# Mamba layer beside an eight-expert layer: homes for weight pieces, places of masks, register loads, output adds and dummy products

## The chip, the cores and the metric

The kernel runs on one core of one Trainium2 chip. The metric is the device time of one execution in microseconds (us); the median of a few executions is what counts. The engines work in parallel and meet through semaphores: TensorE (PE, with its weight loads as PEld), VectorE (DVE), ScalarE (ACT), GpSimd (POOL) and the queue that starts most transfers, SyncE (SP). Names ending in q (PEldq, SPq) are the instruction sequencers of these engines.

## The reference, cut to what matters

Each row of x is normalised; the result goes through two layers side by side, and both are added to x. All shapes are small: 8 batches of 512 tokens, 128 numbers per token.

```
xn = layernorm(x)                                    # 8 x 512 x 128
# layer 1: a state-space layer in chunks, 4 heads of 64
proj = xn @ W_in; K, Q = rotate(rmsnorm(B) + bias), rotate(rmsnorm(C) + bias)
y = intra-chunk(Q, K, decay, x) + Q . state          # the state passes from chunk to chunk of a batch
attn = (y * silu(z)) @ W_out
# layer 2: every token goes to its 2 best experts of 8
h = gelu(w_up[e] @ xn + b_up[e])                     # 512 hidden numbers
ffn = sum over the 2 chosen e of weight * (w_down[e] @ h + b_down[e])
out = x + attn + ffn
```

## The kernel before

The program is written out by hand for each engine, with a semaphore for each step. It has five stages, and the order in which an engine's instructions stand is the order of the text.

*Projections and small sums* (0 to 93 us): normalisation, projections, routing. Each token learns its two experts (`sidx`), and 39 tiles of 256 rows (`XB`) are laid out, each of one expert.

*First recurrence* (to 230 us): batches 0 to 3, one step for each tile of 128 tokens, t = 0 to 15. A step on DVE is `chunk_head` (bias, then sz, xw, xg and the product `mm`, L1131 to L1146), `rotate` (L1106), the sums y and st, and the gated result yg (L1177). PE turns K and Q (`turn_kq`, L1334), makes scores (L1342), z and x (`zx`, L1261 to L1263), state and output products; out_mm (L1391) comes after the next step's scores. ACT copies between banks, makes the exponentials `exps` (L645) from the masked differences `ee`, and at the end of a step copies the output product to `cs` (L724), after waiting for it. POOL makes the mask of the next step (L439) and, in the same steps, the `send`s: 64 indirect transfers (L445) that put each token's row into the lists of its two experts (`rows_by_expert`), 32 for the first choice and 32 for the second. Sixteen sends (`NEARLY`) stand ahead of the first of these masks. In the last step POOL splits the first weight piece into a high and a low half (L464, L466).

*Experts* (to 374 us). The weights come as eight pieces, 0, 2, 4, 6 of `w_up` and 1, 3, 5, 7 of `w_dn`, two experts in each pair. A piece is loaded in float32 (L286) to a place in `stage`, then ACT makes the high half (`high_part`, L734) and DVE the low half (`low_part`, L1203). There are five places: pieces 3, 5 and 7 share one, 4 and 6 another (`STAGE_OF`, L52), so SP starts loads 5, 6 and 7 between the loads of the row tiles 1 to 4, each after a wait for the low half that frees the place:

```
for n in range(XB):
    load_rows(n % 4, n)
    if n in (1, 2, 3):
        sp.wait_ge(S["wx_lo"], n + 2)
        load_piece(n + 4)
```

For tile n PE runs `up` (12 products, L1408 to L1410) and `down` (18 products, L1427 to L1429); ACT the gelus (L747) and `cross_product` (L763); DVE `split_hidden` (L1215, L1217, twice each) and `results` (L1227); POOL scatters the results by token (L526) to `results_by_token`. The order on PE is down(n), up(n+2), down(n+1), up(n+3). The number of a tile's expert is read into a register (`expert`, L1433) after down(n), for tile n + 3.

*Second recurrence* (batches 4 to 7, t = 16 to 31). POOL first waits until all results are written, then starts the load that adds the first results to x in `acc` (`add_results`, L475; 16 in all, two for each batch, the second waiting until the first has landed), then makes the mask of step 17. In every step DVE adds the output product of the step before to `acc` (`finish`, L1185), waiting for the product and for both adding loads of its batch. Batches 0 to 3 are finished four tiles at a time (`finish_batch`, L1192) at the end of the steps in `FINISH_AT`; SP stores a batch at the steps in `STORE_AT`. ACT copies no output product here (`first == 0`, L722).

*End*: finish of t = 31 and the store of batch 7.

## Time and profile before

| what | value |
|---|---|
| median of 3 runs | 520.54 us (512.37 to 523.37) |
| profiled execution, its own time | 518.63 us |
| its span, first to last instruction | 516.8 us |
| busy share of the span | PE 75%, PEld 62%, DVE 80%, ACT 67%, POOL 48% |
| mean granted clock of TensorE | 0.914 of full speed |

The 1.8 us between span and own time lie before the first and after the last instruction. A row of the timeline gives start, length, engine, source line, operation and, in brackets, how long the engine stood idle before it and what ended that. A granted clock of 1.00 is 2.4 GHz and 0.50 is 1.2 GHz.

### The profile page before, as it was taken

How to read it: one execution, taken by the hardware profiler on the slowest of the kernel's cores; microseconds unless marked ns; L12 is line 12 of the kernel's file. 1: busy time of each engine (PE TensorE's matmuls, PEld its weight loads, DVE VectorE, ACT ScalarE, POOL GpSimd, SP SyncE). 2: the span in 40 equal slices, each digit the busy share in tenths (PEclk: the TensorE clock that was granted, in tenths of full speed). 3: DMA queues.
4: the chain of work that ended last, by engine and by line, in shares of the span. 5: the costliest groups of instructions: out<-in, count | busy, mean ns of one | idle time of the engine just before them, and what ended most of it. 6: DMA issues, size and time to landing. Idle time of an engine off the chain costs nothing.

```text
span 516.8 us, 10492 instructions
## 1 busy us (share of the span) xinstructions
PE 387.0 (75%) x2968; PEld 318.9 (62%) x2968; DVE 413.8 (80%) x990; ACT 347.9 (67%) x1043; POOL 247.6 (48%) x303
## 2 busy tenths in 40 slices
PE   1688197388787788672689999999855787777786
PEld 1466154277676677561568887878644676766765
DVE  5867997678988898956658889889945899979884
ACT  4576465747879887774456777767743758668585
POOL 7254254678627767431246677666635254201000
PEclk9989798768999999988779999999995989889898
DMA  8920060113213211152433333333565675622110
GB/s 236 369 96 1 0 202 8 57 49 109 78 42 118 84 58 39 49 36 66 105 75 85 88 87 90 88 85 84 175 171 84 100 120 93 116 83 61 34 50 22
DMA packets 72982, 46.42 MB, mean 90 GB/s; under 512 B 36464, under 2 KB 62848, under 8 KB 72928
## 3 DMA queue, kind: packets, MB, share of 16 engines
q1 hardware_dynamic: 59584, 31.84, 22.6%
q0 software_dynamic: 13056, 13.65, 12.3%
q8 instruction: 27, 0.44, 0.4%
q10 hardware_dynamic: 288, 0.27, 0.3%
q14 instruction: 27, 0.22, 0.1%
HBM read 23.60 MB, written 17.01 MB: 79 GB/s over the span
## 4 chain that ended last, share of the span: by engine, by line
DVE 37%; PE 28%; ACT 13%; issue 11%; DMA 4%; POOL 4%; SPq 1%; ACTq 0%; DVEq 0%; POOLq 0%
DVE hh L1217 6%; PE bank L1342 5%; DVE hh L1215 4%; PE bank L1427 3%; POOL rows_by_expert L445 3%; PE bank L1334 3%; ACT xc L682 3%; PE bank L1360 2%; PE bank L1391 2%; DVE mm L1146 2%; ACT y L695 2%; DMA x_all<-results_by_token 2%; PE bank L1408 2%; ACT hf L747 2%; ACT kqt L661 2%
## 5 line engine op out<-in xcount | busy, mean ns | idle before, releaser
L526 POOL DMA_INDIRECT results_by_token<-el,shift x70 | 73.3, 1047 | 56.8 <-DVE el L1227 43.7
L747 ACT ACTIVATE hf<-bank,bu 128x256 f32<-128x256 f32 x156 | 62.0, 474 | 25.6 <-PE bank L1410 22.8
L445 POOL DMA_INDIRECT rows_by_expert<-x_all,sidx x64 | 67.5, 1055 | 17.9 <-issue 17.0
L1427 PE MATMUL bank<-proj,hh 128*128 x312 | 60.6, 281 | 6.1 <-DVE hh L1217 5.6
L439 POOL TENSOR_SCALAR_AFFINE_SELECT ee<-el 128x512 f32<-128x512 f32 x32 | 30.5, 953 | 70.4 <-ACT em L645 64.1
L1428 PE MATMUL bank<-proj,hh 128*128 x312 | 57.9, 224 | 0.0
L1217 DVE TENSOR_TENSOR hh<-hf,hh 128x512 f16<-128x512 f32 x78 | 55.3, 709 | 2.7
L1408 PE MATMUL bank<-rp,x_all 128*128 128x256 f16 x156 | 44.1, 282 | 16.5 <-DMA rp<-rows_by_expert 14.0
L1342 PE MATMUL bank<-kqt 128*128 128x128 f32 x264 | 45.0, 324 | 13.9 <-ACT kqt L661 12.7
L1334 PE MATMUL bank<-ident,kq 128*128 128x128 f32 x264 | 37.7, 289 | 21.9 <-DVE kq L1119 21.9
L1342 PEld LDWEIGHTS bank<-kqt 128*128 128x128 f32 x264 | 39.1, 227 | 20.7 <-ACT kqt L661 17.7
L1215 DVE CAST hh<-hf 128x512 f16<-128x512 f32 x78 | 34.5, 442 | 20.2 <-ACT hf L747 19.2
L1103 DVE TENSOR_TENSOR kq<-bcn,rowp 128x512 f32<-128x512 f32 x66 | 45.0, 723 | 4.7 <-ACT bcn L651 4.7
L645 ACT ACTIVATE em<-ee,nell 128x128 f32<-128x128 f32 x132 | 42.4, 400 | 5.7 <-POOL ee L439 5.7
L1334 PEld LDWEIGHTS bank<-ident,kq 128*128 128x128 f32 x264 | 30.6, 149 | 25.0 <-DVE kq L1119 24.9
L1377 PEld LDWEIGHTS bank<-xg,mm 128*128 128x128 f32 x256 | 34.9, 200 | 16.6 <-DVE mm L1146 12.1
L1409 PE MATMUL bank<-rp,x_all 128*128 128x256 f16 x156 | 43.8, 281 | 0.0
L1410 PE MATMUL bank<-rp,x_all 128*128 128x256 f16 x156 | 43.7, 280 | 0.0
L1377 PE MATMUL bank<-xg,mm 128*128 128x64 f32 x256 | 34.0, 278 | 10.4 <-DVE mm L1146 10.4
L1427 PEld LDWEIGHTS bank<-proj,hh 128*128 128x128 f16 x312 | 31.3, 100 | 15.8 <-issue 11.8
L475 POOL DMA_DIRECT2D x_all<-results_by_token x16 | 21.1, 1519 | 39.7 <-DMA x_all<-results_by_token 31.7
L661 ACT COPY kqt<-bank 128x512 f32<-128x512 f32 x33 | 19.4, 587 | 29.7 <-PE bank L1334 29.7
(286 smaller groups left out, 1112.3 us busy)
## 6 DMA issues: line engine op xcount, KB each, us to landing
el<-ell_rows SPq DMA_DIRECT2D x36, 256.0 KB, 3.8
rows_by_expert<-cs SPq DMA_DIRECT2D x1, 5280.0 KB, 19.0
x_all<-x SPq DMA_DIRECT2D x16, 256.0 KB, 5.4
x_all<-results_by_token POOLq DMA_DIRECT2D x16, 256.0 KB, 5.2
out<-cs SPq DMA_DIRECT2D x8, 256.0 KB, 3.0
cs<-w_dn SPq DMA_DIRECT2D x3, 512.0 KB, 4.3
rp<-rows_by_expert SPq DMA_TRANSPOSE x78
results_by_token<-el,shift POOLq DMA_INDIRECT x70
```

Of the source, the lines that this page charges most:

```text
L445: pool.indirect_dma_start(xg32, bass.IndirectOffsetOnAxis(ap=sidx[:, 2 * t + k:2 * t + k + 1], axis=0), rows32[:, t, :], None).then_inc(sc ...
L526: pool.indirect_dma_start(yt_dram, bass.IndirectOffsetOnAxis(ap=yidx[:, 2 * n + t:2 * n + t + 1], axis=0), result_home(n, t), None).then_i ...
L747: g = sc.activation(hf[:, half, c * RB:(c + 1) * RB], up_banks[par][half][:, c * RB:(c + 1) * RB], ACT.Gelu, bias=bu[:, 2 * half + c:][:, ...
L1103: s = v.tensor_tensor(k4[:, q], bcn[:, q * P:(q + 1) * P].unsqueeze(1).to_broadcast([P, NH, P]), b4[:, q], ALU.add)
L1215: v.tensor_copy(h, f).then_inc(S["h_hi"], 1)
L1217: v.tensor_tensor(l, f, h, ALU.subtract).then_inc(S["h_lo"], 1)
L1334: m = te.transpose(bank[2 + q][:, h * P:(h + 1) * P], kq[:, par, (q * NH + h) * P:(q * NH + h + 1) * P], ident[:, :])
L1342: m = te.matmul(bank[4][:, h * P:(h + 1) * P], kqt[:, 0, h * P:(h + 1) * P], kqt[:, 1, h * P:(h + 1) * P], start=True, stop=True)
L1377: m = te.matmul(bank[5][:, c], mm[:, h * P:(h + 1) * P], xg[:, par, c], start=True, stop=True)
L1408: te.matmul(ps, w_hi, xgt[:, r, 0, :], start=True, stop=False)
L1427: te.matmul(ps, h, w[:, bass.ds(e2, 2 * P)], start=(c == 0), stop=False)
L1428: te.matmul(ps[:, 0:P], l, w[:, bass.ds(e2, P)], start=False, stop=False)
```

## The change

Six edits. (1) Each weight piece has a place of its own: piece 5 in `kq[:, 1]`, 6 in the first half of `xh`, 7 in that of `xl`, and SP starts loads 6, 7, 4 and 5 ahead of all row tiles. (2) PE waits for the weights only at the first tile that needs a piece, and reads the expert's register after the first three products of `up`, no longer before them. (3) POOL's first mask comes ahead of the sends, the sends end a step earlier, so does the split of piece 0; the mask of step 17 stands ahead of the last tile's scatters. (4) Adding loads start a step later for the second of each batch. (5) In the second recurrence ACT copies the output product for t = 16 to 27 too; DVE's `finish` is left for t = 28 to 31, and batches 4, 5 and 6 join `finish_batch`. (6) PE makes 23 products that nobody reads around the first turn and scores.

```diff
-FINISH_AT = {22: 0, 24: 1, 26: 2, 28: 3}
-STORE_AT = {21: 4, 23: 0, 25: 1, 26: 5, 27: 2, 29: 3, 30: 6}
+FINISH_AT = {21: 4, 23: 5, 24: 0, 26: 1, 27: 2, 28: 6, 29: 3}
+STORE_AT = {22: 4, 24: 5, 25: 0, 27: 1, 28: 2, 29: 6, 30: 3}
-STAGE_OF = (0, 1, 2, 3, 4, 3, 4, 3)
+        stage += [by_chunk(a) for a in (kq[:, 1, :], xh[:, 0:2048].bitcast(F32), xl[:, 0:2048].bitcast(F32))]
...
# SP, ahead of the rows
+            sp.wait_ge(S["zx_mm"], half)
+            for n in (6, 7):
+                load_piece(n)
             sp.wait_ge(S["kq_ready"], half)
             load_piece(4)
+            sp.wait_ge(S["kq_tr"], half)
+            load_piece(5)
...
                 load_rows(n % 4, n)
-                if n in (1, 2, 3):
-                    sp.wait_ge(S["wx_lo"], n + 2)
-                    load_piece(n + 4)
...
# POOL, first recurrence
-            send(0, 0, NEARLY)
-            recurrence(0, BP1, send_some)
+            for n in range(BP1 * TB):
+                mask_next(n)
+                send_some(n)
...
# POOL, last tile's scatters
+                if n == XB - 1:
+                    mask_next(BP1 * TB)
                 pool.wait_ge(S["y_copied"], n + 3)
...
# POOL, second recurrence
-                    add_results(X_ORDER[m], 1)
-                if m + 1 < B:
-                    add_results(X_ORDER[m + 1], 0)
+                    add_results(X_ORDER[m], 0)
+                if 1 <= m < B + 1:
+                    add_results(X_ORDER[m - 1], 1)
...
# ACT
-                    if first == 0:
+                    if i < B - 1:
                         act.wait_ge(S["out_mm"], nxt)
...
# DVE
-                if t > BP1 * TB:
+                if t > (B - 1) * TB:
                     finish(t - 1)
...
-                dve.wait_ge(S["out_copied"], BP1 * TB + 1)
+                dve.wait_ge(S["out_copied"], max(i + 1, BP1) * TB + 1)
...
# PE
+            def keep_busy(n):
+                for _ in range(n):
+                    te.matmul(bank[1][:, :], xh[:, 0:P], wh[:, 0:512], start=True, stop=True)
...
             zx(slice(0, P))
+            keep_busy(8)
+            pe.wait_ge(S["kq_biased"], 2)
+            keep_busy(6)
             turn_kq(0, 0)
+            keep_busy(4)
             scores(0)
+            keep_busy(5)
...
                 for c in range(UC):
+                    if ahead is not None and c == 1:
+                        es.append(expert(ahead))
```

On POOL at the start of the first recurrence, before: the sends stand ahead of the first mask (AFFINE_SELECT) of this stretch.

```order
76 L486 IOTA upper_t 128x78 [waits theta_mm]
77 L445 DMA rows_by_expert<-x_all,sidx 10240x132 [waits row_words,xg_zeroed,sidx_made]
78 L445 DMA rows_by_expert<-x_all,sidx 10240x132 x15
79 L439 AFFINE_SELECT ee<-el 128x512 [waits el_in1,e_exp]
80 L445 DMA rows_by_expert<-x_all,sidx 10240x132 x3
```

The same place of POOL now:

```order
76 L489 IOTA upper_t 128x78 [waits theta_mm]
77 L437 AFFINE_SELECT ee<-el 128x512 [waits e_exp,row_words,el_in1,xg_zeroed,sidx_made]
78 L442 DMA rows_by_expert<-x_all,sidx 10240x132 x12
79 L437 AFFINE_SELECT ee<-el 128x512 [waits el_in2,e_exp]
80 L442 DMA rows_by_expert<-x_all,sidx 10240x132 x4
```

The mask has moved ahead of 16 sends; 12 follow it, and 4 each of the next masks.

On POOL between the experts and the second recurrence, before: two scatters of the last tile (L526), an adding load (L475), then the mask of step 17.

```order
204 L526 DMA results_by_token<-cs,shift 18176x128 [waits y_copied]
205 L526 DMA results_by_token<-cs,shift 18176x128
206 L475 DMA x_all<-results_by_token 128x4x128 [waits y_out3,y_out4,y_out2,x_again4,y_out1,y_out0]
207 L439 AFFINE_SELECT ee<-el 128x512 [waits el_in1,e_exp]
208 L475 DMA x_all<-results_by_token 128x4x128 [waits gath4]
```

The same place now:

```order
203 L437 AFFINE_SELECT ee<-el 128x512 [waits el_in1,e_exp]
204 L532 DMA results_by_token<-cs,shift 18176x128 [waits y_copied]
205 L532 DMA results_by_token<-cs,shift 18176x128
206 L474 DMA x_all<-results_by_token 128x4x128 [waits y_out3,y_out4,y_out2,x_again4,y_out1,y_out0]
207 L437 AFFINE_SELECT ee<-el 128x512 [waits el_in2,e_exp]
```

The mask of step 17 has passed the wait for the last results, the wait for all written results and the first adding load.

On PE between a `down` and the next `up` of the expert stage, before: TENSOR_LOAD reads the register, ISA is register arithmetic.

```order
852 L1429 MATMUL bank<-proj,sel 128x128
853 L1433 TENSOR_LOAD tile_expert
854 L1433 ISA x2
855 L1408 ISA [waits xg_in0,gelu,wx_lo,u0_lo]
856 L1408 MATMUL bank<-rp,x_all 128x256
```

The same place now:

```order
857 L1447 MATMUL bank<-proj,sel 128x128
858 L1426 ISA [waits gelu,xg_in0]
859 L1426 MATMUL bank<-rp,x_all 128x256
860 L1427 MATMUL bank<-rp,x_all 128x256
861 L1428 ISA
862 L1428 MATMUL bank<-rp,x_all 128x256
863 L1451 TENSOR_LOAD tile_expert
864 L1451 ISA x2
```

The register load has moved behind three products, and two of the four semaphores are no longer waited for.

## Rows read from the trace of the kernel before

**Rows 1.** Busy time by stretch: stretch, length, each engine's busy us (instructions), granted clock, DMA share, GB/s

```profile
116.50:211.10 94.60, 75.73 (x583) 65.62 (x582) 83.83 (x202) 79.17 (x277) 59.73 (x64) 0.98 0.23 74
231.00:270.10 39.10, 22.30 (x174) 17.94 (x174) 23.23 (x39) 19.98 (x45) 9.93 (x11) 0.78 0.33 79
270.10:371.00 100.90, 96.77 (x978) 79.81 (x978) 90.52 (x199) 72.33 (x198) 70.72 (x73) 1.00 0.37 90
392.30:450.70 58.40, 45.67 (x304) 40.39 (x305) 52.27 (x118) 38.19 (x132) 23.50 (x21) 0.86 0.64 107
450.70:505.70 55.00, 44.30 (x322) 38.66 (x322) 47.74 (x121) 40.22 (x140) 4.25 (x7) 0.94 0.20 53
```

**Rows 2.** Timeline, start of the first recurrence, POOL and ACT

```profile
114.46 0.65 POOL L439 TENSOR_SCALAR_AFFINE_SELECT ee<-el 128x512 f32<-128x512 f32 x1
115.15 1.28 ACT L645 ACTIVATE em<-ee,nell 128x128 f32<-128x128 f32 x4 [1.40 <-POOL ee L439]
```

**Rows 3.** PE at the start of the first recurrence: a stretch, then timeline rows

```profile
100.50:104.00 3.50, 2.24 (x9) 1.88 (x10) 0.00 (x0) 1.45 (x4) 2.73 (x3) 0.50 0.14 47
...
100.55 1.97 PE L1334 MATMUL bank<-ident,kq 128*128 128x128 f32 x8 [6.14 <-DVE kq L1119]
...
108.58 0.63 PE L1262 MATMUL bank<-wl,xh 128*128 128x512 f16 x1
...
120.15 1.09 PE L1334 MATMUL bank<-ident,kq 128*128 128x128 f32 x8 [1.78 <-DVE kq L1119]
```

**Rows 4.** Start of the experts: timeline, waits, group of DVE from 231 to 270

```profile
240.14 0.37 SPq L286 DMA_DIRECT2D cs<-w_dn  x1
...
245.84 0.39 PE L1408 MATMUL bank<-rp,x_all 128*128 128x256 f16 x1 [8.40 <-DMA rp<-rows_by_expert]
...
PE bank L1408 <- DMA rp<-rows_by_expert: 14.0, 2, 8.4
...
L1215 DVE CAST hh<-hf 128x512 f16<-128x512 f32 x12 | 5.1, 425 | 12.1 <-ACT hf L747 11.9
```

**Rows 5.** Transfers by issue: size of each, median us from issue to landing

```profile
cs<-w_dn SPq DMA_DIRECT2D x3, 512.0 KB, 4.3
...
hh<-w_up SPq DMA_DIRECT2D x1, 512.0 KB, 9.3
```

**Rows 6.** Register load of PE (ns min/median/max); timeline of PEld and DVE late in the experts

```profile
L1433 PEldq TENSOR_LOAD <-tile_expert x39: 296/302/493, 228.8 to 363.1; - x39
L1433 PEldq FUSED_REGOPS  x39: 146/151/165, 229.3 to 363.5; - x39
...
361.05 0.10 PEld L1408 LDWEIGHTS bank<-rp,x_all 128*128 x1 [0.20 <-issue]
...
365.98 0.49 DVE L1215 CAST hh<-hf 128x512 f16<-128x512 f32 x1 [0.24 <-ACT hf L747]
...
366.85 0.10 PEld L1408 LDWEIGHTS bank<-rp,x_all 128*128 x1
```

**Rows 7.** Timeline, start of the second recurrence: ACT, POOL, DVE

```profile
379.26 0.39 ACT L717 COPY ygt<-bank 128x256 f32<-128x256 f32 x1
...
382.76 1.18 POOL L439 TENSOR_SCALAR_AFFINE_SELECT ee<-el 128x512 f32<-128x512 f32 x1
...
383.98 1.28 ACT L645 ACTIVATE em<-ee,nell 128x128 f32<-128x128 f32 x4 [4.33 <-POOL ee L439]
...
392.06 0.29 DVE L1185 TENSOR_TENSOR cs<-bank,x_all 128x128 f32<-128x128 f32 x1 [11.79 <-DMA x_all<-results_by_token]
```

**Rows 8.** Output products: yg and its copy in step 12, waits of finish, length of finish_batch

```profile
199.86 0.41 DVE L1177 TENSOR_TENSOR yg<-y,sz 128x256 f32<-128x256 f32 x1
...
203.31 0.27 ACT L724 COPY cs<-bank 128x128 f32<-128x128 f32 x1 [0.27 <-PE bank L1391]
...
DVE cs L1185 <- PE bank L1391: 10.8, 8, 4.0
...
L1192 DVE TENSOR_TENSOR cs<-cs,x_all x4: 678/686/687, 438.9 to 487.4; 128x512 f32<-128x512 f32 x4
```

More of the change, by code:

```diff
@@ L430, in _, with mask_next @@
                              fill=NEVER, base=0, pattern=[[0, NH], [1, P]], channel_multiplier=-1).then_inc(S["e_masked"], 1)
-            def recurrence(first, last, moves):
-                for i in range(first, last):
-                    for j in range(TB):
-                        n = i * TB + j
-                        pool.wait_ge(S["e_exp"], n + 1)
-                        pool.wait_ge(el_in[(j + 1) % TB], (i + (1 if j < TB - 1 else 2)) * 16)
-                        pl.affine_select(out=heads(ee[:, (j + 1) % 2, :]), in_=heads(el[:, (j + 1) % TB, :]), compare_op=ALU.is_gt,
-                                         fill=NEVER, base=0, pattern=[[0, NH], [1, P]], channel_multiplier=-1).then_inc(S["e_masked"], 1)
-                        moves(i * TB + j)
+            def mask_next(n):
+                pool.wait_ge(S["e_exp"], n + 1)
+                pool.wait_ge(el_in[(n + 1) % TB], 16 * ((n + 1) // TB + 1))
+                pl.affine_select(out=heads(ee[:, (n + 1) % 2, :]), in_=heads(el[:, (n + 1) % TB, :]), compare_op=ALU.is_gt,
+                                 fill=NEVER, base=0, pattern=[[0, NH], [1, P]], channel_multiplier=-1).then_inc(S["e_masked"], 1)
             def send(k, first, last):
@@ L479, in fetch @@
                 m = n - BP1 * TB
+                if m == 0:
+                    for r in range(4):
+                        pool.wait_ge(y_out[r], 32 * len(range(r, LAST_HOME, 4)))
+                    pool.wait_ge(y_out[4], 32 * (XB - LAST_HOME))
                 if m < B:
-                    add_results(X_ORDER[m], 1)
-                if m + 1 < B:
-                    add_results(X_ORDER[m + 1], 0)
+                    add_results(X_ORDER[m], 0)
+                if 1 <= m < B + 1:
+                    add_results(X_ORDER[m - 1], 1)
             pool.wait_ge(S["theta_mm"], B + 2)
@@ L527, in _ @@
                                             result_home(n, t), None).then_inc(y_out[n % 4 if n < LAST_HOME else 4], 16)
-            for r in range(4):
-                pool.wait_ge(y_out[r], 32 * len(range(r, LAST_HOME, 4)))
-            pool.wait_ge(y_out[4], 32 * (XB - LAST_HOME))
-            add_results(X_ORDER[0], 0)
-            recurrence(BP1, B, fetch)
+            for n in range(BP1 * TB, T):
+                if n > BP1 * TB:
+                    mask_next(n)
+                fetch(n)
         @block.scalar
@@ L733, in high_part @@
                 act.wait_ge(w_raw[n], 16)
-                sc.copy(piece(n, 0), stage[STAGE_OF[n]]).then_inc(S["wx_hi"], 1)
+                sc.copy(piece(n, 0), stage[n]).then_inc(S["wx_hi"], 1)
             high_part(1)
@@ L1202, in low_part @@
                 dve.wait_ge(S["wx_hi"], n)
-                v.tensor_tensor(piece(n, 1), stage[STAGE_OF[n]], piece(n, 0), ALU.subtract).then_inc(S["wx_lo"], 1)
+                v.tensor_tensor(piece(n, 1), stage[n], piece(n, 0), ALU.subtract).then_inc(S["wx_lo"], 1)
             low_part(1)
@@ L1432, in expert @@
             def expert(n):
-                return pe.value_load(tile_expert[0:1, n], min_val=0, max_val=(NE - 1) * U)
-            es = [expert(slice(n, n + 1)) for n in range(3)]
-            up(0, 0, es[0], 0)
-            up(1, 1, es[1], 0)
+                e = pe.value_load(tile_expert[0:1, n:n + 1], min_val=0, max_val=(NE - 1) * U)
+                return e, pe.snap(e * 2), pe.snap(e // UC)
+            es = [expert(n) for n in range(3)]
+            up(0, 0, es[0][0], 0)
+            up(1, 1, es[1][0], 0)
             pe.wait_ge(S["bd_made"], 7)
             for n in range(XB):
-                down(n % 2, n, es[n])
-                if n + 3 < XB:
-                    es.append(expert(slice(n + 3, n + 4)))
+                down(n % 2, n, *es[n])
                 if n + 2 < XB:
-                    up((n + 2) % 4, n + 2, es[n + 2], (n + 2) // 4)
+                    up((n + 2) % 4, n + 2, es[n + 2][0], (n + 2) // 4, n + 3 if n + 3 < XB else None)
             recurrence(BP1, B)
```

42 lines of the change are left out of this document (22 added, 20 removed).

## The prediction

> **What bounds the kernel now.** I read the granted clock first, then the busy time by stretch, then the table of waits, and last the timeline and the chain of waits at the seams between the stages. The stretches show no single bound. In the steady first recurrence DVE is busy for 83.83 of 94.60 us, and its 13 steps take 7.28 us each [rows 1]. In the steady expert stage PE is busy for 96.77 of 100.90 us, DVE for 90.52 [rows 1]. Where the stages meet no engine is full: from 231 to 270 us DVE is busy for 23.23 of 39.10 us [rows 1], and at the start of the second recurrence DVE stands still in one long piece, waiting for an adding load. So the time to be had lies at three seams, and I go through them in order of time. Steps are counted by DVE's product mm, which begins each.
>
> **Start of the first recurrence (edits 3 and 6).** Before, the mask of step 1 starts at 114.46, behind 16 sends, and ACT's exponentials wait for it for 1.40 us [rows 2]. With the mask ahead of the sends this wait goes; what is late next is the copy of the gated result that stands ahead of the exponentials on ACT, and it ended those 1.40 us earlier. That is 1.4 us. The sends that follow, four to a step, are as many as the steps of the second choice already have, and the steady steps run at 7.28 us with them [rows 1], so I cost them at nothing; without that cover a late mask costs what it costs here.
>
> PE's unread products aim at the clock. Before, PE did nothing for 6.14 us ahead of the first turn, and in the stretch that followed the granted clock was 0.50, the 1.2 GHz level [rows 3]. The eight turns took 1.97 us there and 1.09 us later, at the 2.4 GHz level [rows 3]: 0.88 us for one such group. Four groups of fp32 products of that kind follow each other on the chain of step 0 (turns, scores, state products, intra-chunk products). If the clock stays up, I count three of them, as part of the scores is hidden by DVE's bias: 3 x 0.88 = 2.6 us. The price is at most that a product is in the way: the longest such product shows 0.63 us at the low clock [rows 3], and about two can overhang a hole, so 1.3 us. Lower end 1.4 - 1.3 = 0.1 us of gain, upper end 1.4 + 4 x 0.88 + 1.1 us for the slow scores that show up once more later = 6.0 us. I take 1.4 + 2.6 = 4.0 us. The split of piece 0 on POOL comes one step earlier and slows the same DVE work there: nothing.
>
> **Start of the experts (edit 1).** PE waits for row tiles twice, 14.0 us in all, 8.4 us of it before tile 2 [rows 4]. The row tile itself was late because SP's load of piece 5 stood in front of it and waited until 240.14 for a low half of DVE [rows 4]. All of that falls away when all eight pieces have places and are asked for ahead of the rows. What is late next is DVE. Of its 15.9 us idle in this stretch (39.10 - 23.23, [rows 1]), 12.1 us stand before the high halves of the hidden values, nearly all on ACT's gelus, which had nothing to work on [rows 4]. The seven low halves still have to be made beside the tiles. I take a gain of 13 us: the 12.1 us and about one of the other idle time. Upper end: all 15.9 us. Lower end: only the longer wait goes, 8.4 us.
>
> The four loads now stand ahead of the rows, 2 MB in all. Their issue begins with the z and x products of tile 15, some 10 us before the rows can start, which still wait for the rotation of step 16; one such load landed after 4.3 us, and after 9.3 us when three were started together [rows 5]. So I cost them at nothing; without that cover they are the second rival.
>
> **Steady experts (edit 2).** Reading the register takes 302 ns on PE's sequencer and the arithmetic behind it 151 ns [rows 6]. The first product of `up` comes 0.20 us late with it; for the last tile, which has no register to read, PEld goes from one to the other without a gap [rows 6]. PE is nearly full, but what repeats is a ring of two tiles: up, gelu, split, down, and the next up into the same banks. DVE still idles for 0.24 us in each tile, on ACT's gelu [rows 6], so it has room. Each ring contains one of those gaps, so at best 0.20 us in two tiles, 0.10 us a tile, for the 33 tiles of the steady stretch: 3.3 us, and a little for the two dropped waits: 3.5 us. Upper end: the gap counts in full for each of 36 loads, 7 us. Lower end: the load behind three products opens the same gap there, 0.
>
> TensorE's queue bears on this. By the Trainium skill (TensorE: Matmul & The Clock Gate, section "Architectural detail: the array is 16× 32×32, not 1× 128×128") TensorE's queue holds 64 instructions; by that the array would have had work throughout the register load before, and moving it would bring 0 instead of 3.5 us. The gap of 0.20 us [rows 6] speaks against it, as it is missing where the load is missing.
>
> **Start of the second recurrence (edits 3, 4, 5).** Two waits stand one behind the other here. The mask of step 17 came at 382.76, behind the written results and an adding load, and ACT's exponentials waited 4.33 us for it [rows 7]. Then `finish` of step 16 held DVE until 392.06, waiting 11.79 us for the second adding load [rows 7], and mm of step 17 follows at 392.3, where the fourth stretch begins [rows 1]. Now the mask stands ahead of the last scatters, and `finish` is gone from this place. What is late next is ACT: its copy of the gated result starts at 379.26 and takes 0.39 us [rows 7], the exponentials after it take 1.28 us [rows 7], so mm can start at about 381.0. That is 392.3 - 381.0 = 11.3 us; POOL's mask beside DVE's last work may cost a few tenths: 11.0 us, range 10 to 12.
>
> **Rest of the second recurrence (edits 4 and 5).** Before, it takes 58.40 us for steps 17 to 24 and 55.00 us for 24 to 31 [rows 1], 113.4 us for 14 steps, 8.1 us each. What leaves DVE: 11 `finish` of 0.29 us and their waits for PE, 10.8 us in all, of which 4.0 us are the very last and stay [rows 8]; together 10 us. What comes: the steps take the form of the first recurrence, with ACT's copy at the end, 14 x 7.28 = 101.9 us [rows 1]. To these I add seven finish_batch of 0.69 us [rows 8], 4.8 us; three `finish` that stay, 0.9 us; the adding loads, which made the steps 17 to 24 dearer by 58.40 - 55.00 = 3.4 us [rows 1] and are as many as before, 3.4 us. One stall is new: finish_batch of batch 5 stands at the end of step 23 and needs that step's own output product, which ACT ended copying 203.31 + 0.27 - (199.86 + 0.41) = 3.3 us after DVE's yg in step 12 [rows 8]; behind it on DVE is queued the whole head of step 24, for which PE and ACT wait, so it counts in full: 3.3 us. Sum 101.9 + 4.8 + 0.9 + 3.4 + 3.3 = 114.3 us against 113.4. I call it 0; at worst the copy delays ACT as well, 12 x 0.3 us [rows 8], 4 us lost; at best the pace of the low-clock steps (0.86 and 0.94 against 0.98, [rows 1]) is won too, 6 us.
>
> **Sum.** 4.0 + 13 + 3.5 + 11 + 0 = 31.5 us. The profiled execution took 518.63 us, which is within the 512.37 to 523.37 us of the runs shown and 1.9 us under their median. 518.6 - 31.5 = 487.1 us; I predict 487.0 us. All lower ends together (0.1 + 8.4 + 0 + 10 - 4 = 14.5) give 504 us, all upper ends (6 + 15.9 + 7 + 12 + 6 = 46.9) give 472 us.
>
> **Rivals.**
> - *The clock is not held* and the register load opens its gap anew, in `up`. For it: PE still has holes between the unread products, as two groups of them wait for DVE in between. Then 4.0 becomes 1.4 and 3.5 becomes 0: 487.0 + 6.1 = 493 us. Against it: each hole is only a part of the 6.14 us before.
> - *The loads collide with the rows.* If the four loads land only one behind the other at 9.3 us each [rows 5], the last lands some 15 us later than I count on, and the first row tiles with it; against 13 us of gain there, 5 us are lost: 492 us. Against it: they were slow when three were started together; at the later place they took 4.3 us.
> - *The queue rule of the sentence above*: the load was hidden before; 487.0 + 3.5 = 490.5 us.
> - *Slower than before: ACT becomes the bound of the second recurrence.* ACT works in order, and behind each of the 12 new copies stand the next step's y, state decay and weighted input. If each copy held ACT for the whole 3.3 us between yg and copy, as the stall in step 23 does to DVE, 12 x 3.3 = 39.6 us would come back: 526.6 us. It decides from 31.5 / 12 = 2.6 us per copy. Against it: in the first recurrence ACT waits 0.27 us there [rows 8].
> - *The edit at the seam doesn't do what it says*: another adding load holds DVE later. finish_batch of batch 4 comes five steps after the load it needs is started, so I see no such place.
>
> **How the numbers follow.** My forecast has 0.62, with a range of its own from 477 to 497 us. The clock and the gap 0.13, the collision 0.10, the queue rule 0.10: these three stay within 490 to 493 us and are also faster. ACT as the bound 0.03, something unseen at the seam 0.02. The range is 474 to 501 us. A change of about 2% is what a measurement of this kernel tells from none: 520.54 - 2% is 510.1 us, far above the top of the range. Faster 0.94, same 0.04, slower 0.02.
>
> **What the profile after would show.** Right: PE has no wait for row tiles beyond 2 us; no DVE wait for an adding load; mm of step 17 about 7.3 us after mm of step 16; the granted clock near 1.00 from the first turn on; an expert tile at 2.95 us; a DVE wait of about 3 us for ACT's copy in step 23. Wrong: waits of PE for rows that remain, a gap in `up` behind its third product, or steps of the second recurrence above 8.1 us.

## The result and the profile after

The changed kernel takes 491.03 us (median of 4 runs, 487.39 to 492.05) where the kernel before, run beside it, takes 518.48 us (median of 4, 512.37 to 523.37). The ratio is 0.9533 with a 95% interval of 0.9425 to 0.9641: faster. The profiled execution of the changed kernel took 487.39 us, its span is 485.6 us, and its mean granted clock 0.954. It is the fastest of the four, so the table below, which sets it against the profiled execution of the kernel before, shows 31.2 us of gain where the medians show 518.48 - 491.03 = 27.5 us.

I set the two traces against each other at events that both have: DVE's first bias (which opens the first recurrence), mm of a step, and the start of DVE's last low half of a tile, called the end of that tile.

| from | to | before | after | gain | predicted |
|---|---|---|---|---|---|
| start of the span | first bias | 96.93 | 97.52 | -0.6 | 0 |
| first bias | mm of step 13 | 106.19 | 103.61 | 2.6 | 4.0 |
| mm of step 13 | mm of step 15 | 18.03 | 18.34 | -0.3 | 0 |
| mm of step 15 | end of tile 5 | 48.40 | 35.61 | 12.8 | 13 |
| end of tile 5 | end of tile 38 | 100.78 | 98.95 | 1.8 | 3.5 |
| end of tile 38 | mm of step 17 | 21.94 | 10.84 | 11.1 | 11.0 |
| mm of step 17 | mm of step 31 | 113.38 | 110.88 | 2.5 | 0 |
| mm of step 31 | end of the span | 11.15 | 9.85 | 1.3 | 0 |
| sum | | 516.8 | 485.6 | 31.2 | 31.5 |

The busy times by stretch of the changed kernel answer to [rows 1]; columns as there, the stretches laid on the same steps and tiles.

```profile
114.60:211.20 96.60, 77.17 (x591) 67.17 (x591) 85.70 (x202) 79.20 (x276) 64.48 (x68) 0.98 0.23 69
231.20:255.60 24.40, 21.18 (x174) 16.12 (x174) 21.32 (x38) 18.66 (x42) 10.35 (x8) 0.84 0.33 67
255.60:354.60 99.00, 94.58 (x978) 77.01 (x978) 90.32 (x199) 72.20 (x198) 71.22 (x75) 1.00 0.39 90
364.90:422.60 57.70, 44.37 (x323) 37.86 (x321) 48.76 (x112) 44.67 (x157) 26.76 (x25) 0.94 0.76 117
422.60:475.80 53.20, 43.24 (x324) 37.10 (x325) 48.27 (x119) 40.80 (x141) 4.13 (x6) 0.97 0.27 58
```

The second row is the largest change: 24.40 us instead of 39.10, with the same 174 products on PE; DVE now idles for 3.1 us there. The first row is 2 us longer than before because POOL's split of piece 0 now falls into it, one step earlier: step 13 takes 10.09 us instead of 8.01, and step 14, where the split stood before, 8.25 instead of 10.02.

The seam to the second recurrence, answering to [rows 7] (timeline of the changed kernel: POOL, ACT, DVE):

```profile
358.55 1.84 POOL L437 TENSOR_SCALAR_AFFINE_SELECT ee<-el 128x512 f32<-128x512 f32 x1
...
363.22 0.39 ACT L722 COPY ygt<-bank 128x256 f32<-128x256 f32 x1
...
363.49 1.29 ACT L650 ACTIVATE em<-ee,nell 128x128 f32<-128x128 f32 x4
364.87 0.69 DVE L1151 TENSOR_TENSOR mm<-bank,em 128x512 f32<-128x512 f32 x1 [0.64 <-PE bank L1352]
```

The mask is ready 2.8 us ahead of the copy, the exponentials follow the copy without a wait, and mm of step 17 comes 7.51 us after mm of step 16, where it took 18.53 us.

The waits of the changed kernel that are left at the places of [rows 4] and [rows 8] (waiting engine, line, releaser: us in all, times, longest):

```profile
ACT cs L729 <- PE bank L1406: 7.9, 15, 1.6
...
PE bank L1426 <- DMA rp<-rows_by_expert: 5.0, 1, 5.0
...
DVE cs L1190 <- PE bank L1406: 3.3, 3, 2.7
...
DVE cs L1197 <- ACT cs L729: 2.7, 1, 2.7
```

The first line is ACT's wait for output products, in both recurrences. PE's waits for row tiles fell from 14.0 to 5.0 us, all of it now ahead of tile 0. `finish` waits 3.3 us instead of 10.8. The last line is the stall that batch 5 makes in step 23. No wait of DVE for an adding load is left.

### The profile page after: what moved, and what is told of

Same layout as the page of the kernel before. It is cut to its first block, busy times and chain, and to the rows that moved or that the text cites. A ratio compares the mean times of both kernels' runs of the same rounds, so it can differ in the third digit from the quotient of the medians.

```text
span 485.6 us, 10494 instructions
## 1 busy us (share of the span) xinstructions
PE 376.1 (77%) x2991; PEld 305.0 (63%) x2991; DVE 408.6 (84%) x981; ACT 350.9 (72%) x1055; POOL 248.6 (51%) x303
## 4 chain that ended last, share of the span: by engine, by line
DVE 38%; PE 32%; ACT 14%; issue 10%; SPq 3%; DMA 2%; DVEq 0%; ACTq 0%
DVE hh L1222 6%; PE bank L1352 5%; DVE hh L1220 4%; PE bank L1445 3%; PE bank L1344 3%; ACT xc L687 3%; PE bank L1375 2%; DVE kq L1108 2%; DVE mm L1151 2%; PE bank L1406 2%; ACT y L700 2%; DVE yg L1182 2%; PE bank L1400 2%; PE bank L1426 2%; ACT hf L752 2%
## 5 line engine op out<-in xcount | busy, mean ns | idle before, releaser
L752 ACT ACTIVATE hf<-bank,bu 128x256 f32<-128x256 f32 x156 | 62.0, 476 | 11.1 <-PE bank L1428 7.0
L437 POOL TENSOR_SCALAR_AFFINE_SELECT ee<-el 128x512 f32<-128x512 f32 x32 | 24.6, 770 | 83.3 <-ACT em L650 83.1
L1445 PE MATMUL bank<-proj,hh 128*128 x312 | 58.5, 275 | 7.8 <-DVE hh L1222 5.7
L1446 PE MATMUL bank<-proj,hh 128*128 x312 | 56.0, 220 | 0.0
L1352 PE MATMUL bank<-kqt 128*128 128x128 f32 x264 | 39.9, 297 | 12.3 <-ACT kqt L666 9.8
L1344 PE MATMUL bank<-ident,kq 128*128 128x128 f32 x264 | 36.3, 282 | 14.7 <-DVE kq L1124 14.7
L1108 DVE TENSOR_TENSOR kq<-bcn,rowp 128x512 f32<-128x512 f32 x66 | 43.3, 696 | 4.5 <-ACT bcn L656 4.5
L1352 PEld LDWEIGHTS bank<-kqt 128*128 128x128 f32 x264 | 34.3, 203 | 19.5 <-ACT kqt L666 16.5
L1445 PEld LDWEIGHTS bank<-proj,hh 128*128 128x128 f16 x312 | 30.6, 98 | 19.4 <-issue 16.0
L1344 PEld LDWEIGHTS bank<-ident,kq 128*128 128x128 f32 x264 | 30.0, 147 | 17.8 <-DVE kq L1124 17.8
L1266 PE MATMUL bank<-wh,xh 128*128 128x316 f16 (+1 forms) x97 | 31.9, 329 | 9.5 <-ACT xh L566 3.1
L687 ACT ACTIVATE xc<-xs_raw,coef 128x64 f32<-128x64 f32 x128 | 34.0, 347 | 0.0
L700 ACT ACTIVATE y<-bank,expell 128x64 f32<-128x64 f32 x96 | 22.2, 314 | 15.6 <-PE bank L1375 15.6
```

Source lines behind the costliest of these rows:

```text
L687: a = sc.activation(xc[:, j % 2, c], xs_raw[:, j % 2, c], ACT.Copy, scale=coef[:, bass.ds(i * (TB * NH) + (j * NH + h), 1)])
L752: g = sc.activation(hf[:, half, c * RB:(c + 1) * RB], up_banks[par][half][:, c * RB:(c + 1) * RB], ACT.Gelu, bias=bu[:, 2 * half + c:][:, ...
L1108: s = v.tensor_tensor(k4[:, q], bcn[:, q * P:(q + 1) * P].unsqueeze(1).to_broadcast([P, NH, P]), b4[:, q], ALU.add)
L1344: m = te.transpose(bank[2 + q][:, h * P:(h + 1) * P], kq[:, par, (q * NH + h) * P:(q * NH + h + 1) * P], ident[:, :])
L1352: m = te.matmul(bank[4][:, h * P:(h + 1) * P], kqt[:, 0, h * P:(h + 1) * P], kqt[:, 1, h * P:(h + 1) * P], start=True, stop=True)
L1445: te.matmul(ps, h, w[:, bass.ds(e2, 2 * P)], start=(c == 0), stop=False)
```

## The experiments

Each kernel is the changed one with one edit, if not said otherwise. Single edits are read in the traces at the events of the table, because the medians of different kernels carry more noise than a term of 1 to 5 us: the kernels ran in groups on different chips (each ratio is to the kernel before on the same chip), and the part ahead of the first bias, where no edit but the first unread products changes anything, took 94.1 to 100.2 us in the profiles of the fourteen kernels of this study. There is one profile of each kernel.

### The unread products

```diff
-            keep_busy(8)
-            pe.wait_ge(S["kq_biased"], 2)
-            keep_busy(6)
             turn_kq(0, 0)
-            keep_busy(4)
             scores(0)
-            keep_busy(5)
```

> The changed kernel without its 23 unread products (results are unchanged). Theory (they hold the clock): the first eight turns take 1.9 us again instead of 1.68, the granted clock between the turns and mm of step 0 falls to about 0.5, and from the first turns to mm of step 1 the kernel loses 1 to 2.6 us, so about 492.5 us where the changed kernel has 491. Rival (the gain at this seam was the mask alone): mm of step 0 to mm of step 1 stays within 0.5 us of 7.64 us, and mm of step 0 does not come later.

Measured: 488.94 us median (487.60 to 491.11), ratio 0.9503 (0.9407 to 0.9599). First bias to mm of step 3 took 33.60 us; it is 35.92 before and 33.28 in the changed kernel's own profile. By that pair the products bring 0.3 us. But in nine of the twelve profiled kernels that have them the same stretch took 30.5 to 30.6 us, in one 31.2, and in two (the changed kernel and batch5_later) 33.3 and 33.4. The stretch from the rotation of step 0 to mm of step 0 (columns as in [rows 1]), first without the products:

```profile
100.10:106.10 6.00, 4.11 (x17) 3.48 (x17) 2.21 (x5) 2.61 (x8) 4.70 (x5) 0.50 0.15 49
```

in the profile of the changed kernel:

```profile
101.10:107.00 5.90, 4.99 (x27) 3.42 (x27) 2.31 (x6) 2.61 (x8) 4.64 (x5) 0.88 0.15 50
```

and in the kernel gates_first below, whose instructions up to here are the same:

```profile
100.40:105.60 5.20, 4.27 (x26) 2.73 (x27) 2.25 (x6) 2.61 (x8) 4.20 (x4) 1.00 0.14 48
```

The clock is 0.50 without the products, and with them it either stays at 1.00 or falls in part. Holding it is worth 33.6 - 30.6 = 3.0 us up to mm of step 3; the profile of the changed kernel is one of the three in which it was not held. Without the products there is one profile only.

Most of these 3.0 us do not last. Steps 3 to 15, without the products and then in gates_first, columns as before:

```profile
130.12:218.66 88.54, 70.49 (x542) 61.16 (x542) 78.19 (x188) 72.54 (x253) 53.80 (x56) 0.98 0.23 75
127.47:217.73 90.26, 71.79 (x545) 62.73 (x543) 78.54 (x186) 72.50 (x253) 54.21 (x57) 0.96 0.30 75
```

From the first bias to mm of step 15 the kernel without the products takes 122.14 us, the nine kernels that held the clock 120.53 to 121.03, the changed kernel 121.95 and the kernel before 124.22. What is left of the held clock there is 1.1 to 1.6 us, and in the changed kernel's profile 0.2 us; why the later steps give the rest back is not shown. The median without the products is not above that of the changed kernel either, so the whole time shows no gain from them. The same pair shows that edit 3 alone, without any unread product, brings 124.22 - 122.14 = 2.1 us.

### The sends ahead of the mask

```diff
-                if n == 0:
-                    send(0, 0, FIRST_SENT)
-                elif n < 6:
+                if 1 <= n < 6:
                     send(0, FIRST_SENT + 4 * (n - 1), FIRST_SENT + 4 * n)
...
+            send(0, 0, FIRST_SENT)
             for n in range(BP1 * TB):
                 mask_next(n)
```

> The changed kernel with its first 12 sends ahead of the mask of step 1 again. Theory (the mask stood behind the sends): ACT's exponentials of step 1 wait for the mask, and mm of step 1 comes about 1.4 us later against mm of step 0 (7.64 becomes about 9 us). Rival (12 sends instead of 16 end early enough): no wait of ACT for the mask, 7.64 us stays.

Measured: 488.05 us median (485.41 to 492.27), ratio 0.9455 (0.9357 to 0.9553); 7.43 us from mm of step 0 to mm of step 1 (6.86 us in the kernels whose clock was held, as it was here), and 30.48 us from the first bias to mm of step 3, as little as with the mask ahead. ACT's exponentials come without a wait:

```profile
112.50 0.39 ACT L721 COPY ygt<-bank 128x256 f32<-128x256 f32 x1
112.76 1.29 ACT L649 ACTIVATE em<-ee,nell 128x128 f32<-128x128 f32 x4
```

The rival holds. Twelve sends end early enough, and with them the order of mask and sends is worth nothing measurable. That the wait of 1.40 us [rows 2] came from the number of 16 is what is left of this edit; a kernel with 16 sends ahead and all else as now was not run.

### Where the loads of pieces 5, 6 and 7 stand

```diff
-            sp.wait_ge(S["zx_mm"], half)
-            for n in (6, 7):
-                load_piece(n)
             sp.wait_ge(S["kq_ready"], half)
             load_piece(4)
-            sp.wait_ge(S["kq_tr"], half)
-            load_piece(5)
...
             for n in range(XB):
                 load_rows(n % 4, n)
+                if n in (1, 2, 3):
+                    sp.wait_ge(S["wx_lo"], n + 2)
+                    load_piece(n + 4)
```

> The changed kernel with a home for each piece, but with the loads of pieces 5, 6 and 7 between the row tiles again, each behind the wait for a low half. Theory (what cost the time is SP's order, the row tile behind a load that waits): PE waits again for row tiles for 8 to 14 us in all, tile 5 ends 13 to 15 us later, about 504 to 506 us. Rival (the shared homes were what delayed, a home for each piece alone brings most): under 6 us lost, below 497 us.

Measured: 496.13 us median (495.50 to 497.20), ratio 0.9624 (0.9531 to 0.9718). The median is under the forecast, and by it the rival comes closer. The place itself says otherwise: mm of step 15 to the end of tile 5 takes 48.34 us, as before the change (48.40), 12.7 us more than in the changed kernel. The rest of this execution was quicker, 3.4 us of it ahead of the first bias and 1.3 us up to mm of step 13 with the clock held; it took 497.2 us, 9.8 us over the changed kernel's profile. SP's order is thus the whole of this term, and a home for each piece brings nothing by itself. SP and PE in this kernel's timeline:

```profile
232.33 0.35 SPq L285 DMA_DIRECT2D kq<-w_dn  x1
...
238.98 0.39 PE L1424 MATMUL bank<-rp,x_all 128*128 128x256 f16 x1 [9.35 <-issue]
```

The load of piece 5 again waits until 232.33 for a low half, and the rows of tile 2 stand behind it on SP. PE stands still for 9.35 us ahead of that tile; the profile names no releaser here ("issue"), so that it is the rows is read from SP's order. The same run shows the price of the new place: here the first tile ends 11.98 us after mm of step 15, in the changed kernel 15.98 us. The early loads cost 4.0 us at the first tile.

### The row gates ahead of the weight pieces

```diff
+            for k in range(2):
+                sp.wait_ge(scat[k], 16 * T)
+            for g, (n0, n1) in enumerate(GATE_GROUPS):
+                sp.dma_start(row_in[g][:, 0:2 * (n1 - n0), :], xg32[2 * n0 * P:2 * n1 * P, P:P + 2].rearrange("(c p) o -> p c o", p=P)).then_inc(g_in[g], 16)
             sp.wait_ge(S["zx_mm"], half)
             for n in (6, 7):
                 load_piece(n)
...
             xgv = xg_dram.rearrange("(b r) c -> b r c", r=RB)
-            for k in range(2):
-                sp.wait_ge(scat[k], 16 * T)
-            for g, (n0, n1) in enumerate(GATE_GROUPS):
...
```

> The changed kernel with the three loads of row gates ahead of pieces 6, 7, 4 and 5 on SP. Theory (the weight pieces ahead of the rows make the gate loads slow to issue, 7.3 us instead of 4.5 us, and these hold up the first row tile): the row tiles are asked for right behind the rotation, 2.4 us earlier, the first tile ends 2.4 to 4 us earlier against mm of step 15 (15.98 us in the changed kernel), and the whole takes 2 to 4 us less. Rival (the row tiles are slow by the pieces that are still landing): the transposes take as much longer as they start earlier, under 1 us gained.

Measured: 481.94 us median (481.00 to 485.06), ratio 0.9336 (0.9255 to 0.9416). The end of tile 0 comes 11.99 us after mm of step 15: all of the 4.0 us are back. (The median falls by 9.1 us against the changed kernel's and the span of the profile by 4.8; only the 4.0 us are read at the place of the edit.) SP and PE in the changed kernel:

```profile
217.29 4.23 SPq L308 DMA_DIRECT2D wrap<-rows_by_expert  x2
221.56 3.10 SPq L308 DMA_DIRECT2D before<-rows_by_expert  x1
...
231.25 0.39 PE L1426 MATMUL bank<-rp,x_all 128*128 128x256 f16 x1 [4.97 <-DMA rp<-rows_by_expert]
```

and with the gates first:

```profile
198.80 1.01 SPq L299 DMA_DIRECT2D wrap<-rows_by_expert  x2
199.86 2.06 SPq L299 DMA_DIRECT2D before<-rows_by_expert  x1
...
220.58 2.11 SPq L317 DMA_TRANSPOSE rp<-rows_by_expert  x1
...
226.06 0.28 PE L1426 MATMUL bank<-rp,x_all 128*128 128x256 f16 x1 [1.51 <-DMA rp<-rows_by_expert]
```

With four weight pieces just asked for, the issue of the three gate loads holds SP for 7.3 us, and alone for 3.1 us. SP comes to the row tiles at 224.66, 2.4 us after the rotation that they wait for; with the gates first they are asked for at once, and the first product follows 5.5 us later instead of 6.6 us. In the kernel before, with one weight piece just asked for, the same issue took 4.5 us.

### The steady experts: load, arithmetic, waits

Register load behind `down` and ahead of `up`:

```diff
-                    if ahead is not None and c == 1:
-                        es.append(expert(ahead))
...
                 down(n % 2, n, *es[n])
+                if n + 3 < XB:
+                    es.append(expert(n + 3))
                 if n + 2 < XB:
-                    up((n + 2) % 4, n + 2, es[n + 2][0], (n + 2) // 4, n + 3 if n + 3 < XB else None)
+                    up((n + 2) % 4, n + 2, es[n + 2][0], (n + 2) // 4)
```

> The changed kernel with PE's register load for tile n + 3 behind `down` and ahead of `up` again. Theory of the prediction (a gap of 0.20 us in each ring of two tiles): the 33 tiles from 5 to 38 take 3.5 us longer than in the changed kernel (98.95 us there). What the trace after suggests (the gap only moved ahead of `down`): 1.8 us longer. Queue rule: 0.

Measured: 486.07 us median (484.38 to 492.32), ratio 0.9422 (0.9322 to 0.9523); the 33 tiles take 98.76 us against 98.95, both at a granted clock of 1.00. The place of the load is worth nothing. Two more kernels look for the 1.8 us in the rest of edit 2. Register arithmetic ahead of `down`:

```diff
                 pe.wait_ge(S["h_lo"], 2 * n + 2)
+                e2, e4 = pe.snap(e * 2), pe.snap(e // UC)
...
-                return e, pe.snap(e * 2), pe.snap(e // UC)
...
```

> The changed kernel with the register arithmetic for `down` (two times 151 ns) ahead of `down` again, the register load staying behind three products of `up`. Theory (this arithmetic, and not the place of the load, was the 1.83 us of the steady experts): the 33 tiles from 5 to 38 take 1.8 us longer than 98.95 us, about 100.8 us, and the gap ahead of `up` is back. Rival (the dropped waits did it): 98.9 us.

Measured: 491.59 us median (491.25 to 491.93), ratio 0.9535 (0.9476 to 0.9593); the 33 tiles take 99.06 us: nothing either. Met waits in every tile:

```diff
-                if n == 0:
-                    pe.wait_ge(S["u0_lo"], 1)
-                if n in (2, 4, 6):
-                    pe.wait_ge(S["wx_lo"], n)
+                pe.wait_ge(S["u0_lo"], 1)
+                if n >= 2:
+                    pe.wait_ge(S["wx_lo"], 2 * min(n // 2, TB - 1))
...
-                if n in (0, 2, 4, 6):
-                    pe.wait_ge(S["wx_lo"], n + 1)
+                pe.wait_ge(S["wx_lo"], 2 * min(n // 2, TB - 1) + 1)
```

> The changed kernel with the waits for the halves of the weight pieces in every tile again, which are all long met there. Theory (met waits cost next to nothing): the 33 tiles from 5 to 38 take 98.9 us, within 0.5 us. Rival (three waits in each tile made the 1.83 us): 100.8 us.

Measured: 489.11 us median (486.73 to 491.48), ratio 0.9487 (0.9408 to 0.9565); the 33 tiles take 100.36 us. In the twelve kernels without these waits they take 98.34 to 99.57 us, 99.10 in the mean, so the waits account for some 1.3 of the 1.8 us (0.8 to 2.0); this kernel and the one before (100.78 us) are the only two profiles with them. The group of PE's weight loads that opens the four parts of `up`, over the 33 tiles (count, busy us, mean ns, idle us before them); the changed kernel, register load behind three products:

```profile
L1426 PEld LDWEIGHTS bank<-rp,x_all 128*128 x128 | 12.4, 97 | 5.2 <-issue 1.6
```

the register load ahead of `up`, without the waits:

```profile
L1424 PEld LDWEIGHTS bank<-rp,x_all 128*128 x128 | 12.4, 97 | 4.1 <-issue 0.5
```

the waits back, register load behind three products:

```profile
L1425 PEld LDWEIGHTS bank<-rp,x_all 128*128 x128 | 12.4, 97 | 8.6 <-issue 6.8
```

The group mixes the first weight load of `up` with the fourth, which stands behind the register load in the changed kernel, so I take them apart in the timeline. A tile of the changed kernel:

```profile
344.63 0.10 PEld L1426 LDWEIGHTS bank<-rp,x_all 128*128 x1
...
344.79 0.10 PEld L1428 LDWEIGHTS bank<-rp,x_all 128*128 x1
345.03 0.10 PEld L1426 LDWEIGHTS bank<-rp,x_all 128*128 x1
```

and one with the waits back:

```profile
340.18 0.10 PEld L1425 LDWEIGHTS bank<-rp,x_all 128*128 x1
...
340.35 0.10 PEld L1427 LDWEIGHTS bank<-rp,x_all 128*128 x1
340.72 0.10 PEld L1425 LDWEIGHTS bank<-rp,x_all 128*128 x1 [0.27 <-issue]
```

Mean gap over 32 tiles ahead of the first and of the fourth weight load of `up`:

| register load | waits | first | fourth |
|---|---|---|---|
| ahead of `up` (kernel before) | three | 0.17 us | 0.02 us |
| ahead of `up` | dropped | 0.07 us | 0.02 us |
| behind three products (changed kernel) | dropped | none | 0.13 us |
| behind three products | three | none | 0.23 us |

The gap stands where the register load stands, and the three waits make it some 0.10 us longer at either place. In the last tile, which has no register load ahead of it or in it, all four kernels have 0.01 us or less, with the waits or without. So moving the load moved its gap, and dropping the waits shortened it. A kernel without any register load was not tried, so what the load costs by being there at all stays open.

### The two waits at the seam

The mask of step 17 late:

```diff
-                if n == XB - 1:
-                    mask_next(BP1 * TB)
...
             for n in range(BP1 * TB, T):
-                if n > BP1 * TB:
-                    mask_next(n)
+                if n == BP1 * TB:
...
+                    add_results(X_ORDER[0], 0)
+                mask_next(n)
                 fetch(n)
```

> The changed kernel with the mask of step 17 behind the wait for the written results and the first adding load again; the output rows stay with ACT. Theory (two waits stood one behind the other at the seam; the mask is the shorter one): ACT's exponentials wait about 4.3 us for the mask, and mm of step 16 to mm of step 17 takes 11.5 to 12 us instead of 7.51 us. Rival (the mask's wait was covered): 7.5 us stays.

Measured: 491.70 us median (2 runs, 491.14 to 492.26), ratio 0.9515 (0.9422 to 0.9608); mm of step 16 to mm of step 17 takes 11.76 us. The medians do not tell the two kernels apart; the seam does.

```profile
366.73 1.76 POOL L437 TENSOR_SCALAR_AFFINE_SELECT ee<-el 128x512 f32<-128x512 f32 x2
...
367.95 1.28 ACT L648 ACTIVATE em<-ee,nell 128x128 f32<-128x128 f32 x4 [4.48 <-POOL ee L437]
```

`finish` kept on DVE, with the mask early:

```diff
-                    if i < B - 1:
+                    if first == 0:
                         act.wait_ge(S["out_mm"], nxt)
...
-                if t > (B - 1) * TB:
+                if t > BP1 * TB:
                     finish(t - 1)
```

(the tables of batches and the order of adding loads as before.)

> The changed kernel with the mask of step 17 ahead, but with `finish` on DVE in every step of the second recurrence, the old order of adding loads and the old table of batches. Theory (the wait of `finish` for the second adding load ends last): the seam stays at 18 to 18.5 us from mm of step 16 to mm of step 17, so the mask alone brings nothing, and the kernel takes about 11 us more than the changed one, 502 us. Rival (each edit brings its own wait): about 14.2 us at the seam, 498 us.

Measured: 496.76 us median (2 runs, 495.52 to 498.01), ratio 0.9613 (0.9516 to 0.9711); 19.74 us at the seam.

```profile
374.67 0.29 DVE L1191 TENSOR_TENSOR cs<-bank,x_all 128x128 f32<-128x128 f32 x1 [13.01 <-DMA x_all<-results_by_token]
```

The median is 5.7 us above the changed kernel's where 11 were expected, the profiled span 10.6 us above its. Of the 11.0 us at the seam, the early mask alone brings nothing (19.74 against 18.53, so rather a loss), `finish` moved alone brings 6.8 (11.76), and the mask 4.2 more once `finish` is gone (7.51).

### Batch 5 later

```diff
-FINISH_AT = {21: 4, 23: 5, 24: 0, 26: 1, 27: 2, 28: 6, 29: 3}
+FINISH_AT = {21: 4, 24: 0, 25: 5, 26: 1, 27: 2, 28: 6, 29: 3}
-STORE_AT = {22: 4, 24: 5, 25: 0, 27: 1, 28: 2, 29: 6, 30: 3}
+STORE_AT = {22: 4, 25: 0, 26: 5, 27: 1, 28: 2, 29: 6, 30: 3}
```

> The changed kernel with batch 5 finished in step 25 instead of step 23 (and its store one place later). Theory (the stall of 2.73 us in step 23 holds DVE, and all wait for DVE): mm of step 23 to mm of step 24 falls from 10.02 us to about 7.3 us, and the kernel takes 2.7 us less. Rival (the rows behind the stall only wait elsewhere, for ACT or for an adding load): mm of step 31 comes less than 1 us earlier against mm of step 17 (110.88 us there).

Measured: 479.68 us median (479.04 to 483.48), ratio 0.9306 (0.9225 to 0.9386); step 23 to 24 takes 6.67 us, and 17 to 31 takes 104.81 us, 6.1 us less. Steps 23 and 24 of the changed kernel, columns as in [rows 1]:

```profile
412.54:422.56 10.02, 5.69 (x44) 4.68 (x43) 6.94 (x16) 7.00 (x25) 2.50 (x3) 1.00 0.35 65
422.56:430.27 7.71, 6.88 (x42) 5.80 (x43) 6.58 (x17) 3.75 (x11) 0.00 (x0) 0.78 0.26 64
```

and with batch 5 in step 25:

```profile
408.05:414.72 6.67, 5.43 (x44) 4.59 (x43) 6.28 (x16) 5.77 (x20) 1.87 (x2) 1.00 0.49 83
414.72:421.38 6.66, 5.33 (x44) 4.58 (x43) 6.59 (x16) 4.98 (x16) 0.63 (x1) 1.00 0.17 55
```

The stall costs 3.35 us in its own step, and in this pair 1.05 us in the next one, whose granted clock is 0.78 after it and 1.00 without it. The 6.1 us are twice the 2.7 us expected. Of the rest, 1.4 us lie in step 20, ahead of the edit (8.07 us at a clock of 0.78 against 6.67 us at 0.96); they are no work of it, as seven of the eight other profiled kernels with the stall have 6.66 to 6.89 us there. But the 1.05 us are too few: in seven of the nine kernels with the stall step 24 takes 8.95 to 9.18 us at a clock of 0.53 to 0.67, as here in gates_first:

```profile
415.66:424.77 9.11, 8.10 (x42) 7.25 (x43) 6.67 (x17) 3.75 (x11) 0.00 (x0) 0.65 0.23 63
```

That is 2.3 to 2.5 us on top of the 3.35 us. From step 17 to 31 the nine kernels with the stall take 110.27 to 115.04 us, the three without 103.38 to 105.72 us.

### Both, and a longer first group

> The changed kernel with both edits of gates_first and batch5_later. Theory (two separate losses, 4.0 us ahead of the first tile and 6.1 us in the second recurrence): mm of step 15 to the end of tile 0 takes 12.0 us, mm of step 17 to mm of step 31 takes 105 us, and the median is about 476 us, some 5 us under each of the two alone. Rival (one of them was luck of the clock in its execution): 105 becomes 108 us or more, and the median stays at 479 us or above.

Measured: 478.08 us median of 6 (473.35 to 480.30), ratio 0.9267 (0.9210 to 0.9323). Mm of step 15 to the end of tile 0 takes 11.99 us and step 17 to 31 takes 103.38 us, so both losses are gone, as the theory has it; the median lies 2 us above its 476 and under the rival's 479. With the two edits the kernel is faster than the one before and, by intervals of the ratio that do not overlap (0.9210 to 0.9323, 0.9425 to 0.9641), than the changed kernel. The two halves of the second recurrence:

```profile
362.60:414.20 51.60, 41.05 (x321) 35.56 (x320) 47.94 (x110) 43.39 (x152) 26.59 (x24) 1.00 0.86 129
414.20:466.00 51.80, 41.70 (x326) 36.08 (x324) 48.78 (x119) 42.07 (x146) 5.00 (x7) 1.00 0.26 62
```

The whole second recurrence runs at a granted clock of 1.00, and DVE is busy for 94% of it (96.72 of 103.40 us).

```diff
-            keep_busy(8)
+            keep_busy(17)
             pe.wait_ge(S["kq_biased"], 2)
```

> As both, with 17 instead of 8 unread products in the first group, so that PE has no hole of 2.14 us ahead of the second group. Theory (the hole is what lets the granted clock fall, in three of nine executions with unread products): the clock is 1.00 from the first group to mm of step 3 in the profile, and the median is 0 to 2 us under both. Rival (the clock falls for another reason, or the longer group delays the first turns): the first turns start later than 3.0 us behind the first bias, or the median is the same or higher.

Measured: 477.45 us median of 6 (474.01 to 483.81), ratio 0.9296 (0.9234 to 0.9358). The clock stayed at 1.00 in its profile, but so it did in that of both; the two cannot be told apart. The first bias to mm of step 3 takes 30.58 us here and 30.60 in both, so the longer group delays nothing. PE's hole, its idle time between the first two groups of these products, is 0.20 us here; 2.14 or 2.15 us stand in the other eleven kernels with them, of which eight held the clock and three did not. The hole alone does not decide it, and whether it has a part stays open.

## Why the prediction was right

The forecast of 487.0 us is 4 us under the median and 0.4 us from the profiled execution; 474 to 501 us held it. The near hit on the profiled execution is in part luck, as that was the fastest of four: by the medians the 31.5 us were 4 us too many. The two terms that carry it came out in place and in size, and the small ones missed both ways and cancelled: two were too large by 3.1 us together, two that I had put at nothing gave 3.8 us, and the start of the span and steps 13 to 15 took 0.9 us back.

- **Start of the first recurrence, 4.0 us, measured 2.6.** The parts came out otherwise than forecast. Edit 3 brings 2.1 to 2.3 us, not 1.4, and not by the order of mask and sends; 12 sends instead of 16 are what is left to explain it. The clock, put at 2.6 us, brings 3.0 us at step 3 where it is held and 1.1 to 1.6 us by step 15, and I took it as held always; in the changed kernel's profile it brings 0.2 to 0.3 us. My own doubt, that holes between the groups remain, does not settle it, as the same hole stands in eight kernels that held the clock.
- **Start of the experts, 13 us, measured 12.8.** The mechanism (SP's load in front of the row tile) is shown: with the old order all 12.7 us come back. The size is right by two errors. "I cost them at nothing", of the four loads ahead of the rows, was wrong: they cost 4.0 us at the first tile, near the 5 us of the second rival, though through the issue of the gate loads on SP, and only to a small part through slower transposes; the four pieces landed after 4.0, 5.3, 7.5 and 7.6 us, not one behind the other at 9.3. Against the kernel before, the first tile ends 2.2 us later (15.98 against 13.75). Behind tile 0 the gain was larger than I took, 34.65 - 19.63 = 15.0 us up to tile 5, near my upper end; 15.0 - 2.2 = 12.8.
- **Steady experts, 3.5 us, measured 1.8.** The step that failed is that moving the register load takes its gap out of the ring. The gap does belong to the load, as it is missing where the load is missing; but it went along, to 0.13 us behind the third product, as my lower end had it, and the place of the load is worth nothing (98.76 against 98.95 us). The larger part of the 1.8 us was the three met waits in each tile, which I had put down as "a little". By the Trainium skill (TensorE: Matmul & The Clock Gate, section "Architectural detail: the array is 16× 32×32, not 1× 128×128") TensorE's queue holds 64 instructions. The queue rival, which I worked out from that, was right in its 0 us for the move; that the load was hidden altogether the traces do not bear out, as the weight loads stand still for 0.07 to 0.23 us behind it.
- **Seam, 11.0 us, measured 11.1.** Two waits one behind the other, of which `finish` ends last: shown by undoing one and the other.
- **Rest of the second recurrence, 0, measured 2.5 us.** The new stall in step 23 came where it was put, 2.73 us of wait, 3.35 us of step; what it does to the clock of step 24 was not in the sum. The sum of 114.3 us was 3.4 us too large (110.88 measured), and its main term is where: the pace of 7.28 us was that of the first recurrence with its sends, but step 22 takes 6.65 us here, and 14 steps of that are 93.1 us instead of 101.9. The other terms, 12.4 us in the sum, then make up 17.8 us; which of them were too small no run separates. ACT did not become the bound: it waits 1.6 us at most for an output product.
- **After mm of step 31, 1.3 us** that I did not have: the last wait of `finish` is 2.7 us instead of 4.0.

Two of the three signs that I had named for a wrong forecast are there: PE still waits 5.0 us for the rows of tile 0, and `up` has a gap behind its third product. Of the signs for a right one, the granted clock near 1.00 from the first turn on is missing in the changed kernel's profile (0.88), and an expert tile takes 98.95 / 33 = 3.00 us, not 2.95.

## What to carry to other kernels

Where stages meet, look at what a DMA queue issues in order: a load that waits for its place, or a small load behind large ones, holds everything behind it, and moving three gate loads brought back 4.0 us. Undo one of two waits that stand behind each other at a time, as the shorter one shows no gain until the longer is gone. A stall on the busiest engine can cost more than its length: after the 3.35 us of step 23 the next step ran at a granted clock of 0.53 to 0.78 and took 0.9 to 2.5 us more. When a gap is to be closed by moving an instruction, look for it at the new place too.

## What was not expected of the hardware

- Waits that had long been met cost PE time beside a register load: three per tile make the gap at the load some 0.10 us longer (0.23 against 0.13 us behind three products) and the 33 tiles about 1.3 us longer (100.36 against 99.10 us). In the last tile, which has the waits but no load, no gap shows.
- The issue of a transfer takes longer on SP's queue behind large loads: 7.3 us for three gate loads instead of 3.1.
- With the same unread products (one kernel has nine more) the granted clock at the start of the first recurrence stayed at 1.00 in most profiled executions and fell in three of twelve, with the same hole of 2.14 us on PE in both; what decides is not shown.
